# Two layers of routed experts and recurrences: layer 0's pairs of batches in groups of one and three, with routing and mixers behind the first group's opening

### What does this kernel compute?

```python
xn = _layernorm(x)
s  = _L0_attn_ref(xn, ...)       # prev = scan(state*d + x_t); sigmoid(r_in @ Wr.T) * (v_in @ Wv.T @ Wo.T)
g  = _silu(_L0_ffn_ref(xn, ...)) # rms norm; shared expert 128-512-128 + top 2 of 8 experts, relu
x  = x + s * g
xn = _layernorm(x)
s  = _L1_attn_ref(xn, ...)       # 16 states per feature, per token:
                                 #   h = exp(dt*A)*h + (dt*x)*B;  y = sum_n h*C;  then @ Wout.T + bout
g  = _silu(_L1_ffn_ref(xn, ...)) # top 2 of 8 experts, exact gelu, layer norm of the result
x  = x + s * g
```

### What was edited?

Layer 0's first group holds pair 0 alone, and the second the pairs 1, 2 and 3; 15 and 31 blocks in place of 23 and 23. Layer 1's groups stay two and two. The opening is one list with a number of halves ahead of each entry (`BETWEEN`): routing of pairs 1 to 3 and the mixers of all batches now stand behind group 0's opening. A group's table is a stage apart from its count, the gate of the first mixer (`rv`) is a stage apart from `v_in`, and the zero fills are issued as eight stages (`pad`). Batch 2 has a shorter list of stages (`quick`), and `AT` and `PACE` are new.

```diff
-PAIRS = [[0, 1], [2, 3], [0, 1], [2, 3]]
+PAIRS = [[0], [1, 2, 3], [0, 1], [2, 3]]
...
-    "gap": 8,
+    "gap": 4,
     "scatter": [2, 2, 1, 2],
-    "flight": 1,
-    "landing": 2,
-    "gather0": [33, 34, 42, 46],
-    "chain": [0, 6, 20, 32, 36, 48],
-    "route1": [4, 11, 47, 54],
-    "dt": [10, 19, 36, 54, 71, 86, 99],
-    "gather1": [71, 78, 86, 90, 109, 113, 110, 114],
-    "chain2": [82, 87, 91, 94, 107, 115, 126, 120],
-    "single": 28,
+    "flight": 2,
+    "landing": 6,
+    "gather0": [21, 23, 25, 31, 34, 33],
+    "chain": [6, 9, 33, 41, 45, 45],
+    "route1": [1, 13, 21, 14],
+    "dt": [3, 16, 38, 52, 75, 89, 105],
+    "gather1": [86, 93, 103, 99, 112, 110, 118, 106],
+    "chain2": [94, 96, 93, 102, 117, 121, 123, 119],
+    "single": 44,
 }
-PACE = "12111211121112111121112111211121121112111211102212211022122110221221102212211022122110221231101212311012123110121222120212221222"
+PACE = "22222222222222222222222212222110233212222132132211121222121211221121023211310222223212222132122222321222222213221222220322321311"
+BETWEEN = "10200111021111111221121011111111112020101111111121111111111100001001001020000"
+NTH_OF = {LEAD: 0, LEAD + BLOCKS[0]: 1}
+
+SENDS = {3: 1, 5: 2, 7: 3}
...
-GM_HELD = {"logits": "route", "rank": "place", "logits1": "route1", "set": "lo"}
-
-ROOM = {"DVE": 4.5, "ACT": 6.5, "POOL": 5.0}
+GM_HELD = {"logits": "route", "rank": "place", "logits1": "route1", "set": "lo", "open": "table"}
+
+ROOM = {"DVE": 4.5, "ACT": 7.2, "POOL": 5.0}
...
-    halves(2)
-    go(("rank", 0, 0), ("place", 0, 0), *scatters(0, 0)[0:3], ("logits", 1), *scatters(0, 0)[3:], ("route", 1), ("index", 1), ("mask", 1))
-    halves(1)
-    go(("rank", 0, 1), ("place", 0, 1), *scatters(0, 1), ("open", 0, 0), ("table2", 0, 0), ("table3", 0, 0), ("xT", 0), ("stats", 2), ("power", 2), ("xT", 1), ("norm", 1), ("load", 3))
-    for stages in (
-            [*mix(0)], [("r_in", 0)], [("v_in", 0), ("stats", 3), ("power", 3)], [*mix(1)], [("xT", 2), ("r_in", 1)],
-            [("v_in", 1)], [("weight", 0), ("yslot", 0, 0)], [("weight", 1), *mix(2)], [("r_in", 2)], [("v_in", 2), ("xT", 3)]):
+    opening = [
+        [("xT", 0)],
+        [("rank", 0, 0), ("place", 0, 0), *scatters(0, 0)],
+        [("xT", 1)],
+        [("open", 0, 0), ("table", 0, 0), ("table2", 0, 0), ("table3", 0, 0), *pads(0, 0)],
+        [("logits", 1), ("norm", 1), ("load", 3)],
+        [("route", 1), ("index", 1), ("mask", 1)],
+        [("rank", 0, 1)],
+        [("place", 0, 1)],
+        [*mix(0)],
+        [("stats", 2), ("power", 2), *scatters(0, 1)],
+        [("r_in", 0)],
+        [("v_in", 0), ("xT", 2)],
+        [("rv", 0), *mix(1)],
+        [("r_in", 1)],
+        [("v_in", 1), ("xT", 3)],
+        [("rv", 1), ("weight", 0)],
+        [("yslot", 0, 0)],
+        [("rows", 2)],
+        [("nT", 4), ("norm", 2)],
+        [("nT", 5)],
+        [("logits", 2)],
+        [("route", 2), ("index", 2)],
+        [("mask", 2)],
+        [("rank", 0, 2)],
+        [("place", 0, 2)],
+        [("stats", 3), ("power", 3), *scatters(0, 2)],
+        [*mix(2)],
+        [("r_in", 2)],
+        [("v_in", 2), ("xT", 4)],
+        [("rv", 2), ("rows", 3)],
+        [("nT", 6)],
+        [("nT", 7)],
+        [("logits", 3)],
+        [("route", 3), ("index", 3)],
+        [("mask", 3)],
+        [("rank", 0, 3)],
+        [("place", 0, 3), *scatters(0, 3)],
+        [("open", 0, 1)],
+        [("table", 0, 1)],
+        [("table2", 0, 1)],
+        [("table3", 0, 1)],
+        pads(0, 1)[0:3],
+        pads(0, 1)[3:5],
+        pads(0, 1)[5:8],
+        [*mix(3), ("xT", 5)],
+        [("r_in", 3)],
+        [("x_load", 0), ("x_load", 1), *gathers(0, 0), *gathers(0, 1)],
+        [("v_in", 3), ("norm", 3)],
+        [("rv", 3), *mix(4)],
+        [("r_in", 4)],
+        [("v_in", 4), ("xT", 6)],
+        [("rv", 4), *mix(5)],
+        [("r_in", 5)],
+        [("v_in", 5), ("xT", 7)],
+        [("rv", 5), *mix(6)],
+        [("r_in", 6)],
+        [("v_in", 6)],
+        [("rv", 6), *mix(7)],
+        [("r_in", 7)],
+        [("weigh_a", 0), ("v_in", 7)],
+        [("weigh_b", 0), ("add_b", 0), ("tanh", 0), ("early", 0)],
+        [("rv", 7)],
+        [("x1a", 0), ("x1b", 0), ("x1", 0)],
+        [("stats1", 0), ("mean1", 0), ("power1", 0)],
+        [("weight", 1)],
+        [("nmr1", 0), ("xn1", 0)],
+        [("weight", 2)],
+        [("x1T", 0)],
+        [("weight", 3)],
+        [("x_store", 0), ("dt", 0)],
+        [("yslot", 0, 1)],
+        [("soft", 0), ("set", 0, 0)],
+        [("dta", 0), ("dtu", 0)],
+        [("lo", 0, 0), ("abar", 0, 2), ("set", 0, 2)],
+        [("weigh_a", 1), ("lo", 0, 2)],
+        [("spread_b", 0), ("bx", 0), ("abar", 2, 4)],
+        [("weigh_b", 1), ("add_b", 1)]]
+    for stages, between in zip(opening, BETWEEN + "0"):
+        for _ in range(int(between)):
+            if at[0] == 2 * limit[0]:
+                half()
+                begin(NTH_OF[limit[0]])
+            half()
         go(*stages)
-        halves(1)
-    upto(2 * LEAD)
-    begin(0)
-    for stages in (
-            [*mix(3)], [("rows", 2), ("nT", 4)], [("norm", 2), ("nT", 5), ("r_in", 3)], [("v_in", 3)], [("logits", 2)], [("route", 2), ("index", 2), ("mask", 2)],
-            [("rank", 0, 2), ("place", 0, 2), *scatters(0, 2)], [("xT", 4)], [*mix(4)], [("r_in", 4)], [("v_in", 4), ("rows", 3)],
-            [("nT", 6), ("xT", 5)], [("nT", 7)], [("logits", 3)], [("route", 3), ("index", 3), ("mask", 3)],
-            [("rank", 0, 3), ("place", 0, 3), *scatters(0, 3)], [("norm", 3)], [("open", 0, 1), ("table2", 0, 1), ("table3", 0, 1)], [*mix(5)], [("r_in", 5)],
-            [("v_in", 5), ("xT", 6)], [*mix(6)], [("r_in", 6)], [("v_in", 6), ("xT", 7)], [*mix(7)], [("r_in", 7)], [("v_in", 7)],
-            [("weight", 2)], [("weight", 3)], [("yslot", 0, 1)]):
-        go(*stages)
-        halves(1)
-    begin(1)
-    upto(2 * ENDS[0] + 2)
-    go(*gathers(0, 0), *gathers(0, 1), ("x_load", 0), ("x_load", 1))
-    halves(AT["gap"])
-    go(("weigh_a", 0), ("weigh_b", 0), ("add_b", 0), ("tanh", 0), ("early", 0), ("x1a", 0), ("x1b", 0), ("x1", 0), ("stats1", 0),
-       ("mean1", 0), ("power1", 0), *gathers(0, 2))
-    halves(2)
-    go(("nmr1", 0), ("xn1", 0), ("x1T", 0), ("x_store", 0), ("dt", 0), ("soft", 0), ("set", 0, 0))
-    halves(2)
-    go(("dta", 0), ("dtu", 0), ("lo", 0, 0), ("abar", 0, 2), ("set", 0, 2))
-    go(("weigh_a", 1), ("lo", 0, 2), ("spread_b", 0), ("bx", 0), ("abar", 2, 4), ("weigh_b", 1), ("add_b", 1), *gathers(0, 3))
...
+    def quick(b):
+        return [(0, ("weigh_a", b)), (0, ("weigh_b", b), ("add_b", b), ("tanh", b)), (0, ("x1a", b), ("x1b", b)), (0, ("x1", b), ("stats1", b)),
+                (0, ("mean1", b), ("power1", b)), (1, ("nmr1", b), ("xn1", b), ("x_store", b), ("x1T", b)), (0, ("dt", b)), (0, ("soft", b), ("set", b, 0)),
+                (1, ("lo", b, 0)), (0, ("set", b, 2), ("dta", b)), (0, ("dtu", b)), (0, ("lo", b, 2))]
...
         sent[p] = put(t, [(1, *scatters(1, p)[w * i:w * i + w]) for i in range(8 // w)])[-1]
         for g in range(2):
             if p == PAIRS[2 + g][-1]:
-                t = put(t, [(1, ("open", 1, g)), (1, ("table2", 1, g)), (1, ("table3", 1, g)), (1, ("yslot", 1, g))])[-1] + 1
-                put(max(t, sent[p] + AT["landing"]), [(0, ("begin", 2 + g))])
+                t = put(t, [(1, ("open", 1, g)), (0, ("table", 1, g)), (1, ("table2", 1, g)), (1, ("table3", 1, g)), (1, ("yslot", 1, g))])[-1] + 1
+                padded = put(t, [(1, *pads(1, g)[i:i + 4]) for i in range(0, E, 4)])[-1]
+                put(max(padded, sent[p] + AT["landing"]), [(0, ("begin", 2 + g))])
         routed[0] = t
 
     turned, stored = {0: 0}, {0: 0}
@@ -254,20 +321,25 @@
     for b in range(1, B):
         if b >= 2:
             t = AT["chain"][b - 2]
-            if b >= 4:
-                g = put(max(AT["gather0"][b - 4], weighed[b - 2] + 1), [(1, s) for s in gathers(0, b)])
-                t = max(t, g[-1] + AT["flight"])
+            if b == 2:
+                put(max(AT["gather0"][0] - 2, stored[0]), [(1, ("x_load", b))])
+                t = put(AT["gather0"][0], [(0, s) for s in gathers(0, b)])[-1] + 2
+                at_beat = put(t, quick(b))
+                weighed[b], gated[b], turned[b], stored[b] = at_beat[1], at_beat[3], at_beat[5], at_beat[5]
+                assert at_beat[-1] < 2 * NS - 1, at_beat
+                send(0)
+                continue
+            g = put(max(AT["gather0"][b - 2], weighed[b - 2] + 1), [(1, s) for s in gathers(0, b)])
+            t = max(t, g[-1] + AT["flight"])
             put(max(t - 2, stored[b - 2]), [(1, ("x_load", b))])
-            at_beat = put(max(t, gated[b - 1] - 2), chain(b))
+            at_beat = put(max(t, gated[b - 1] - 2, sent[b // 2 - 2] - 7 if b >= 4 else 0), chain(b))
             assert b < 4 or at_beat[9] > sent[b // 2 - 2], (b, at_beat, sent)
```

(25 more changed lines are left out.)

### What does the profiler show before the change?

The page is one execution under the profiler, slowest core; times in us unless marked ns, Lnnn a source line. Parts: engine busy times, 40 slices in busy tenths (PEclk is TensorE's granted clock), DMA queues, the critical chain, the costliest instruction groups (busy, mean ns, idle before and its releaser), DMA issues.

```text
span 923.0 us, 13580 instructions
## 1 busy us (share of the span) xinstructions
PE 672.8 (73%) x3700; PEld 555.2 (60%) x3700; DVE 636.0 (69%) x1411; ACT 465.8 (50%) x987; POOL 469.3 (51%) x405
## 2 busy tenths in 40 slices
PE   3867987999377889597775879995598697953311
PEld 2767886899346766486554657873486575731100
DVE  5556345411249996589578969888387995986974
ACT  1423644455356667262726576763558847533202
POOL 2465156002653336527777722776666462267672
PEclk9779998999669999689986989998698989865555
DMA  5133355678456457212662735563574754513120
GB/s 156 56 107 116 92 172 174 196 242 257 120 159 185 145 163 202 72 37 82 181 172 79 237 110 170 175 186 124 183 206 138 235 159 127 169 49 83 48 60 23
DMA packets 87874, 130.25 MB, mean 141 GB/s; under 512 B 12532, under 2 KB 63605, under 8 KB 87798
## 3 DMA queue, kind: packets, MB, share of 16 engines
q1 hardware_dynamic: 54786, 95.03, 34.7%
q10 hardware_dynamic: 24820, 17.56, 5.9%
q0 software_dynamic: 8192, 16.79, 5.9%
HBM read 83.20 MB, written 29.36 MB: 122 GB/s over the span
## 4 chain that ended last, share of the span: by engine, by line
PE 26%; DVE 22%; POOL 21%; issue 17%; ACT 7%; DMA 4%; SPq 2%; DVEq 0%; ACTq 0%; POOLq 0%
PE PH L686 9%; PE PY L696 8%; POOL rows_in L1075 7%; POOL y L1108 7%; POOL xin L1097 4%; DVE hb L1420 4%; DVE hb L1430 3%; DVE hb L1415 3%; PE GX L611 2%; POOL abar L1097 2%; PE GM L668 2%; ACT abar L947 1%; PE GM L635 1%; POOL nTs L1097 1%; ACT hid L867 1%
## 5 line engine op out<-in xcount | busy, mean ns | idle before, releaser
L1108 POOL TENSOR_TENSOR y<-y,hb 128x512 f32<-128x512 f32 x120 | 155.1, 1292 | 165.6 <-DVE hb L1430 163.0
L867 ACT ACTIVATE hid<-PH,wst 128x256 f32<-128x256 f32 x368 | 151.1, 471 | 149.9 <-PE PH L686 147.6
L696 PE MATMUL PY<-wst,hid 128*128 128x128 f32 x1472 | 195.4, 290 | 17.2 <-DVE yb L1329 17.2
L696 PEld LDWEIGHTS PY<-wst,hid 128*128 128x128 f32 x1472 | 190.4, 206 | 23.6 <-issue 16.8
L1075 POOL DMA_INDIRECT rows_in<-xr,slot x128 | 137.2, 1072 | 117.2 <-issue 71.4
L686 PE MATMUL PH<-xgT,wst 128*128 128x256 f32 x736 | 192.2, 408 | 3.9 <-ACT xgT L853 3.5
L1420 DVE TENSOR_TENSOR_SCAN hb<-abar,hb 128x512 f32<-128x512 f32 x128 | 170.9, 1335 | 0.7
L686 PEld LDWEIGHTS PH<-xgT,wst 128*128 128x128 f32 x736 | 148.5, 208 | 28.6 <-issue 7.1
L718 PE MATMUL PB<-bc,pick 128*128 128x512 f32 x128 | 75.2, 588 | 110.6 <-DVE hb L1415 108.0
L1097 POOL DMA_INDIRECT xin<-rows_out,yslot x96 | 107.6, 1121 | 56.2 <-issue 52.3
L718 PEld LDWEIGHTS PB<-bc,pick 128*128 128x128 f32 x128 | 27.7, 216 | 151.4 <-DVE hb L1415 131.0
(11 more groups left out here) (197 smaller groups left out, 1025.4 us busy)
## 6 DMA issues: line engine op xcount, KB each, us to landing
wst<-in_ew SPq DMA_DIRECT2D x92, 578.0 KB, 4.3
bc<-hl SPq DMA_DIRECT2D x128, 128.0 KB, 2.7
xg<-rows_in SPq DMA_DIRECT2D x92, 128.0 KB, 3.2
rows_out<-yb ACTq DMA_DIRECT2D x92, 128.0 KB, 3.3
rows_in<-zero SPq DMA_DIRECT2D x36, 128.0 KB, 5.8
rows_in<-xr,slot POOLq DMA_INDIRECT x128
xres<-in_x ACTq DMA_DIRECT2D x8, 256.0 KB, 3.4
x<-xres ACTq DMA_DIRECT2D x8, 256.0 KB, 3.4
```

The lines of the kernel that those rows point to most:

```text
L696: last = pe.matmul(PY[:, j * P:(j + 1) * P], hid[m % 2][c][:, j * P:(j + 1) * P], w_second(w, c), start=c == 0, stop=c == C - 1)
L867: last = act.activation(hid[m % 2][c][:, :], PH[h][:, i * BLOCK:(i + 1) * BLOCK], ACT.Relu if layer0(m) or m not in ORD else ACT.Gelu, bia ...
L1108: pool.tensor_tensor(y[b % 2][:, :], y[b % 2][:, :], hb[t % HST][:, :], ALU.add).then_inc(y_sum, 1)
```

### What were the times without the change?

| what | value |
|---|---|
| time, median of 3 (range) | 930.43 us (926.28 to 935.97) |
| profiled execution | 924.83 us, span 923.0 us |
| TensorE busy | 672.8 us (73%), 3700 matmuls |
| VectorE busy | 636.0 us (69%) |
| ScalarE busy | 465.8 us (50%) |
| GpSimd busy | 469.3 us (51%) |
| mean granted TensorE clock | 0.847 of full speed |
| chain that ended last | PE 26%, DVE 22%, POOL 21%, issue 17%, ACT 7%, DMA 4% |

### What was predicted before the run?

TensorE was taken to bound the kernel up to the first state scan, then 128 serial state steps at 4.9 us. Start 35 us earlier, 17 us paid back: 930 - 35 + 17 = 912 us, range 888 to 936.

### Faster or slower?

Faster: a run takes 3.2% less time than it did.

The kernel after took 902.0 us (median of 4, 899.58 to 903.65) against 933.13 us of the kernel before in the same runs (926.28 to 935.97): ratio 0.9675, 95% interval 0.961 to 0.9739. It is 31 us faster.

What follows compares the result with a forecast made beforehand.

Steps and rivals of the forecast that it cites:

- The start, forecast 35 us earlier: Opening up to the first state step: it should come about 35 us earlier, from terms of 20, 12 and some 5 us.
- Its first term: Ahead of the first state step: 65 halves of units instead of 76, 11 x 1.85 = 20 us less.
- The other two terms, 12 and 5 us: Opening: routing and mixers fill TensorE's idle time from 222 to 275 us (12 us); shorter wait ahead of group 0's blocks (5 us).
- the sum: Whole kernel: 930 - 35 + 17 = 912 us, range 888 to 936; faster by over 1% at 0.62.
- 12 us from filling TensorE's idle time beside the gathers: From 222 to 275 us TensorE is busy only 33 us; routing and mixers fill that, for another 12 us.
- 5 us from a shorter wait ahead of group 0's blocks: The wait ahead of group 0's blocks, part of 25 us idle in 40 to 174 us, shrinks by some 5 us.
- 17 us paid back in the first 22 steps, at 5.7 us a step: First 22 state steps: two halves each (3.7 us), two picks and transposes, about 5.7 us against 4.9, 17 us in all.
- The strongest other side, 942 us through batches 2 and 3 from group 1: Both batches' chains and layer 1's first group start later, steps from 32 wait, about 942 us; slower by over 1%: 0.16.

### Why was the prediction right, and where its terms were not?

The main cause, outright: the state steps start 42 us earlier (first scan at 229.8 us in place of 272.0), because the first group is smaller and, in the new order of the opening, its first block and the second group's rows come earlier. With the smaller group and the old order of the opening the first scan gained 18.4 us (253.6 us; the kernel took 922.4 us against 931.3). With all of the new order but pair 1's routing, which stayed ahead of group 0's opening, it gained 11.4 us more (242.2 us; 914.5 us), and with pair 1's routing behind that opening the last 12.4 us (229.8 us; 902.0 us). The two causes need one another: the new order with groups of two and two moved the first scan by 4.0 us and the time by 7 us (924.4 us), as TensorE then stood 10.8 us for rows that wait for pair 1's scatters. Grouping alone gave 9 us, order alone 7 us (0.9 and 0.7%), both 31 us (3.3%).

Point by point:

- **The start, forecast 35 us earlier: right in direction, 7 us short.** Its first term was 11 halves less of TensorE's work at 1.85 us, 20 us. It held: with the grouping alone the first scan came 18.4 us earlier, and in the whole change TensorE had 146 matmuls less ahead of the first product, 23.2 us. The other two terms, 12 and 5 us, stood for what the new order does, and that was worth 23.8 us. 5.7 us of TensorE's time came from matmuls that took 154 in place of 159 ns each, at a granted clock of 0.93 in place of 0.90, which the sum did not have.
- **12 us from filling TensorE's idle time beside the gathers: the size was off, and the place that matters was missed.** Idle time between first gather and first product fell from 18.9 to 10.5 us. But that stretch as a whole grew by 11 us. The 53 us that the first gather gained arose before it.
- **5 us from a shorter wait ahead of group 0's blocks: the term that was mis-sized most.** It took the idle time for a wait of the blocks for group 0's opening. In the trace TensorE waited 13.7 us between 40 and 92 us for `rin`, the input of a mixer, which VectorE makes (14.1 us with the smaller group and the old order, where the granted clock was 0.77 and TensorE did 204 matmuls; the new order did 334 at 1.00). With the mixers in their new places and pair 1's routing still ahead, that wait was gone, but others for VectorE stood in its place: 14.3 us idle, 233 matmuls at 0.86. It took both moves to fill the stretch, and group 0's first rows were turned at 93.9, 77.4 and 71.6 us in the three kernels. The clock fell behind those waits: eight `r_in` matmuls took 2.08 us right after a wait and 1.05 us in the new order. The Trainium skill, "TensorE: Matmul & The Clock Gate", Part 1, has the array at 1.2 GHz when it has been idle and 2.4 GHz under load; by that rule a wait costs more than its length, and the trace agrees, with twice the time for the same matmuls.
- **Pair 1's routing, which the sum did not name, was worth 12.4 us.** With it ahead of group 0's opening the first block came 5.8 us later and TensorE stood 5.7 us for pair 2's rows. The statistics of pair 3 then reached GpSimd 12.1 us later (110.1 us in place of 98.0), and the last scatter left at 164.8 us in place of 152.4.
- **17 us paid back in the first 22 steps, at 5.7 us a step: wrong.** The first 24 steps took 112.9 us, 4.7 us each, against 118.9 us before. The two halves alone are 1.73 + 1.79 = 3.52 us in the trace, where the sum had 3.7. The 1.85 us of a half already held the turns of the blocks' rows, so if they are the transposes that the sum added, they were counted twice. And it took the picks at their mean over the whole kernel, 0.59 and 0.52 us, in which the steps at half clock weigh in; with two halves a step the granted clock was 1.00 from 240 to 320 us, and the pick of B took 0.48 us there at the median.
- **What was paid back: 19 us by the last scan (42.2 - 23.4), close to the 17 forecast, but elsewhere, so that the size was met by luck.** Steps 24 to 32 lost 18 us, and all but 2.5 of it was back by step 80. Freeing batch 2 of its wait for group 1 (it read rows of the first group instead, with all work kept), with every other stage held, brought step 32 5.7 us forward and left the time at 899.5 us, no difference; some 13 of the 18 us went along with batch 2's own stages into the steps ahead. For good the lead fell behind step 80, from 45.7 to 23.4 us, and 14 us of that in steps 80 to 88, where VectorE waited 22.6 us for `down` matmuls, against 5.2 us before. It fell by 21 to 26 us in every kernel measured with the new grouping and steps, whatever its start, and by 0.2 us in the one with the old grouping and steps. In the new steps layer 1's blocks are packed closer: their 92 halves stand in steps 55 to 106 in place of 38 to 106, and from 510 to 774 us TensorE is busy for 234.1 of 264 us (89%), against 265.9 of 340 us (78%) from 460 to 800 us before. That this packing is the cause is read from the traces; no run took it apart.
- **The strongest other side, 942 us through batches 2 and 3 from group 1: it did not come**, because what steps 24 to 32 lose is slack by step 80.
- **The sum, 912 us with 888 to 936, held 902.0 us.** It forecast the right sign and about two thirds of the size (18 to 21 us of 31, by which median of before is taken). With the terms as measured, 42 us and 19 us, it would give 930 - 42 + 19 = 907 us. The other 5 us stay open; the traces cannot show them, as the profiled executions are 25 us apart and the medians 31.

### What carries over to other kernels?

When one engine's list of stages starts a long serial chain, follow each thing that the chain's first link waits for to its last issuer, and fix them together: here a smaller first group and a new order of the stages gave 9 and 7 us alone and 31 us together. Price an instruction from the stretch in which it will run, not from its mean over the kernel: here the pick of B took 0.48 us where TensorE was busy throughout and the granted clock 1.00, and 0.59 us on the mean. Look also for the engine behind a wait: when the wait for `rin` was taken away alone, TensorE stood as long for other results of VectorE. After a schedule change by an automatic placement, hold all other stages in place before a difference is put down to the one that was moved.

### What did the runs show that was not expected?

- Placement alone is worth as much as a change of structure: two kernels with the same work and the same freed batch 2, which differ in where the stages of layer 1's first scatters and of batches 3 and up were put, took 924.4 and 899.5 us.
- GpSimd's last 32 scatters set group 1's start: each keeps GpSimd for 0.95 us and the next follows at 1.25 us at the soonest. They cannot begin before VectorE's statistics of pair 3, for which GpSimd stood idle 12.1 us in the kernel after and 23.4 us with pair 1's 16 scatters put ahead of pair 2's power, and the last one moved by 12.5 us. So it is not the row's length alone, but when it may start. The Trainium skill, "DMA: Bandwidth & Descriptors", section "SWDGE vs HWDGE vs iDMA", says that for a DMA issued from GpSimd a program on that engine computes the descriptors; by that, each scatter is work of GpSimd itself, and the trace agrees, with 0.95 us of GpSimd for each.
- A store of group 0 waited for group 1's rows, because it stood behind work for that group's first blocks in ScalarE's list (data ready at 148.6 us, issued at 168.9 us, behind rows whose fetch began at 158.2 us). It held the first gather until 171.6 us. The chain that ended last does not run through that gather, so an earlier store need not bring the first scan forward; no run moved it.
